# Gathering VectorE's waits in a sorting kernel: fewer semaphore increments ahead of conditional moves and maxima

**Profile.** One profiled execution on the slowest core, in us unless ns is written; L12 is line 12 of the kernel. 1 busy time (PEld: TensorE's weight loads), 2 busy tenths in 40 slices (PEclk: granted clock), 3 DMA queues, 4 the chain that ended last, 5 costly groups with the idle time before them and its releaser, 6 DMA issues. The chain is left out here.

```text
span 7313.0 us, 76698 instructions
## 1 busy us (share of the span) xinstructions
PE 6048.6 (83%) x16985; PEld 3132.3 (43%) x16985; DVE 5625.4 (77%) x6713; ACT 2711.6 (37%) x4185; POOL 3137.3 (43%) x3512
## 2 busy tenths in 40 slices
PE   7989988888787878787878787878787878788888
PEld 5545544444343434343434343434343434344454
DVE  3011012999899989898999898999999999998860
ACT  0000000444444444444444444444444444444341
POOL 2233033545454545354545454545454545454440
PEclk9989999999999989899999899999999999999999
DMA  3355364000000000000000000000000000000101
GB/s 87 115 150 147 116 141 135 20 14 14 14 14 14 14 14 14 14 14 14 14 14 14 14 14 14 14 14 14 14 14 14 14 14 14 14 14 14 59 20 47
DMA packets 118210, 262.95 MB, mean 36 GB/s; under 512 B 39164, under 2 KB 49922, under 8 KB 117682
## 3 DMA queue, kind: packets, MB, share of 16 engines
q1 hardware_dynamic: 70322, 180.18, 6.9%
q0 software_dynamic: 47360, 77.17, 4.7%
HBM read 222.43 MB, written 34.58 MB: 35 GB/s over the span
## 5 line engine op out<-in xcount | busy, mean ns | idle before, releaser
L1107 PE MATMUL mask_ps<-key,neg_ident 125*125 125x480 f32 (+7 forms) x4128 | 1929.0, 588 | 717.8 <-DVE key L1383 711.5
L1309 ACT COPY mask_ps<-key 125x960 f32<-125x960 f32 (+7 forms) x1136 | 952.5, 838 | 1762.8 <-DVE pay L1425 1383.8
L1205 POOL TENSOR_TENSOR pay<-pay_rest,pay 125x360 int32<-125x360 int32 (+11 forms) x1104 | 882.0, 799 | 1472.8 <-DVE pay L1408 1471.0
L1107 PEld LDWEIGHTS mask_ps<-key,neg_ident 125*125 125x125 f32 x4128 | 745.0, 196 | 1680.7 <-DVE key L1383 1203.4
L1408 DVE COPY_PREDICATED pay<-mask_ps,pay 125x480 f32<-125x480 int32 (+5 forms) x1104 | 1229.8, 1114 | 116.8 <-PE mask_ps L1107 80.1
L1198 POOL TENSOR_TENSOR pay_rest<-pay 125x360 int32<-125x360 int32 (+11 forms) x1104 | 878.1, 795 | 812.4 <-DVE pay L1425 512.2
L1374 DVE TENSOR_TENSOR key<-mask_ps,key 125x480 f32<-125x480 f32 (+5 forms) x1104 | 1084.4, 982 | 40.4 <-PE mask_ps L1107 35.0
L1383 DVE TENSOR_TENSOR key<-mask_ps,key 125x480 f32<-125x480 f32 (+5 forms) x1104 | 1087.7, 985 | 8.3
L1107 PE MATMUL mask_ps<-key_top,neg_ident 125*125 125x480 f32 (+3 forms) x1472 | 613.7, 543 | 317.9 <-DVE key_top L1383 303.8
L1425 DVE COPY_PREDICATED pay<-mask_ps,pay_rest 125x600 f32<-125x600 int32 (+9 forms) x1104 | 832.2, 754 | 39.7
L1323 ACT COPY pay_rest<-pay 125x600 f32<-125x600 f32 (+9 forms) x1104 | 678.6, 615 | 425.3 <-DVE pay L1425 232.6
(11 more groups left out here) (178 smaller groups left out, 5855.2 us busy)
## 6 DMA issues: line engine op xcount, KB each, us to landing
w_rel<-L_gnn_W SPq DMA_DIRECT2D x16, 2304.0 KB, 23.4
w_exp<-L_ffn_ed_w SPq DMA_DIRECT2D x16, 2304.0 KB, 8.4
messages_dram<-y_out SPq DMA_DIRECT2D x16, 1875.0 KB
w_exp<-L_ffn_eg_w SPq DMA_DIRECT2D x16, 1152.0 KB, 5.3
w_exp<-L_ffn_eu_w SPq DMA_DIRECT2D x16, 1152.0 KB, 7.8
root_w<-L_gnn_root SPq DMA_DIRECT2D x2, 2304.0 KB
w_exp<-L_ffn_sg_w SPq DMA_DIRECT2D x4, 1152.0 KB, 5.8
w_exp<-L_ffn_su_w SPq DMA_DIRECT2D x4, 1152.0 KB, 8.5
```

The costliest lines, as they stand in the source:

```text
L1107: last = pe.matmul(mask, neg_ident[0:TP, 0:TP], operand, start=False, stop=True, skip_group_check=True)
L1205: pool.tensor_tensor(second, shares(pay_was(u))[1].bitcast(I32), first, ALU.subtract).then_inc(pays_taken, 1)
L1309: act.copy(seed_of(u), compared(u)[0]).then_inc(seeded, 1)
```

**Old kernel.**

- time, median of 3 runs: 7316.7 us (7311.38 to 7317.13)
- profiled execution: 7314.8 us, span 7313.0 us
- VectorE (DVE) busy: 5625.4 us, 77%, 6713 instructions
- TensorE (PE) busy: 6048.6 us, 83%, 16985 matmuls
- ScalarE (ACT) busy: 2711.6 us, 37%
- GpSimd (POOL) busy: 3137.3 us, 43%
- granted TensorE clock, mean: 0.938 of full speed

**Task.**

```python
for i in range(E):                                   # E = 16, K = 384
    gate_feature = hidden_states * pe[i] @ gate_w + gate_b
    gate_weight, gate_idx = jax.lax.top_k(gate_feature, K)
    gate_weight = jax.nn.softmax(gate_weight, axis=-1)
    gathered = jnp.take_along_axis(hidden_states, gate_idx, axis=-1)
    y = y + _moe_mlp(gathered * gate_weight, eg_w[i], eu_w[i], ed_w[i])
```

**Patch.** Ahead of a first conditional move up to three waits, each with an increment behind it, become up to three waits with one increment behind them. The increment between a maximum's waits and the maximum goes, so the maximum carries its waits itself; the same is done for the products at the end of a sort. `second_pays` keeps its wait and its increment.

```diff
@@ -1370,7 +1370,6 @@
                 dve.wait_ge(seeded, i * NU + (u + 1))
                 if s > 0 and (part == 0 or s < APART):
                     dve.wait_ge(mask_made, i * NU + NEEDS[u])
-                    settle(dve, sort_waits)
                 dve.tensor_tensor(results(u)[0], seed_of(u), compared(u)[1], ALU.max).then_inc(maxed, 1)
 
             def smaller_keys(i, u):
@@ -1395,16 +1393,14 @@
                     dve.copy_predicated(first, mask_of(u), row_b)
                 elif s == FLIP:
                     dve.wait_ge(pays_done, i * NU + FIRST[FLIP])
-                    settle(dve, sort_waits)
                     dve.wait_ge(pays_taken, i * SUMS[NU] + SUMS[FIRST[FLIP]])
                     settle(dve, sort_waits)
                     dve.copy_predicated(larger, mask_of(u), second).then_inc(pays_done, 1)
                 else:
                     dve.wait_ge(pay_copied, i * MOVES[NU] + (MOVES[u] + 1))
-                    settle(dve, sort_waits)
                     if SHARED[u]:
                         dve.wait_ge(pays_added, i * SUMS[NU] + (SUMS[u] + 1))
-                        settle(dve, sort_waits)
+                    settle(dve, sort_waits)
                     dve.copy_predicated(larger, mask_of(u), second).then_inc(moved, 1)
 
             def second_pays(i, u):
```

**Estimate beforehand.** VectorE was taken to set the pace in the sort. Late maxima 13 us plus first moves 4 us made about 17 us, taken from 7316.7 us: 7300 us, range 7280 to 7320.

**After the run.** New time over old: 0.9968, so close to no change.

The kernel took 7295.6 us (median of 10 runs, 7291.2 to 7312.4) where the kernel before took 7320.4 us (10 runs, 7311.2 to 7332.1): ratio 0.9968, 95% interval 0.9959 to 0.9978, that is 23 us less by the ratio (25 us between the medians). The profiled execution took 7294.4 us, its span is 7292.5 us; it has 73889 instructions where the one before had 76698, 2809 fewer, all of them semaphore instructions of VectorE (7197 before, 4388 after).

A forecast was written before the change was run, and what follows sets the result against it.

The forecast's parts named there:

- Increments are hidden while the engine works: Early part of the sort, VectorE without holes: increments are passed during the instruction before, so removing them gives nothing.
- An increment ahead of a late maximum costs 0.11 us, 120 times, 13 us: Late maxima waiting for TensorE's mask, on the path: 120 waits each start 0.11 us earlier, 13 us go.
- Two increments ahead of a first move cost 0.22 us where the mask comes last; 4 us in all: First moves on `pay`, 45 mask waits: two increments leave, at most 10 us, 4 counted as the next slot absorbs part.
- The increments that stay keep their price: Second moves, whose wait for the first move stands on an increment: that increment stays and its price, 0.11 us, remains.
- The other side: Late maxima held at their own wait start 0.11 us later at 120 places: 13 us more, 7330 us; slower by over 0.2%: 0.13.

**Why the prediction was right in its time and wrong in its terms.**

The forecast was 7300 us with 7280 to 7320 as its range, 17 us gained; 7295.6 us was measured, 23 us gained (0.9968 of before, 0.9959 to 0.9978).

**Main cause.** What made the kernel faster are the maxima that carry their waits themselves: with that part alone the kernel took 7294.4 us (0.9959), with only the first conditional moves changed 7342.8 us (1.0026). On VectorE's own queue the maxima save about 0.65 us a sort, 10 us in 16 sorts, read from sorts of one kind while TensorE was kept near full clock by filler matmuls. The increment that left the products at the end of a sort adds 0.14 us a sort, 2 us in all (they started 0.17 us behind the reciprocal's end before and 0.04 us after). The rest of the 23 us is put down to TensorE's half-clock stretches, which fell otherwise once VectorE's work had moved by fractions of a microsecond. That share is argued from the runs with fillers and not shown by itself: how the 23 us divide without fillers was not measured, and the two traces don't settle it. Of the 20.5 us between their spans 10.7 us lie in the 14 sorts and 4.3 us in the last one, but 3.8 us ahead of the first sort, where nothing was changed.

- **Increments are hidden while the engine works.** Right where the engine is busy: in the early part a maximum started 0.11 us before its predecessor's end with and without the increment, and putting as many increments back, behind the moves, left the time at 7292.8 us. That the early part gives nothing at all was wrong: two early maxima a sort wait for ScalarE's seed with VectorE idle or nearly so, and gained 0.12 to 0.13 us each.
- **An increment ahead of a late maximum costs 0.11 us, 120 times, 13 us.** This step failed in size. The late maxima gained 0.02 to 0.03 us each, at seventeen places a sort 0.36 us, some 6 us in 16 sorts. The increment had carried both waits in one instruction; without it one wait needs an instruction of its own and only the other goes onto the maximum, so the count stayed at 76698 instructions. The estimate came from another pair, a second move against a minimum, and not from the instruction that was taken away.
- **Two increments ahead of a first move cost 0.22 us where the mask comes last; 4 us in all.** The price was right: 0.19 to 0.21 us were saved at three places a sort with TensorE filled, and two further increments ahead of every first move cost 0.19 us at such places. The term was not: two stalls of 0.35 us a sort, at fixed places of the shorter code, took it back, and with TensorE filled the first moves alone took 7209.7 us against 7208.3 us.
- **The increments that stay keep their price.** Right: second moves still start 0.15 us behind the first.
- **Missing: TensorE's clock.** The prediction treated the wait for a mask as fixed. It is not: after the same 1.11 us of idle time the same six matmuls took 2.20 us at full clock in the kernel before and 3.89 us at half clock in the one with only the first moves changed, and the conditional move behind them waited 1.31 us or nothing. Taking the idle places of TensorE's queue away with matmuls that compute nothing of use cut the kernel before from 7319.3 to 7208.3 us and made the 20 us vanish by which the kernel with only the first moves changed had been slower. The Trainium skill, in TensorE: Matmul & The Clock Gate, section A second HAM failure mode: psum-queue depth-cycling, tells of another kernel in which short idle times between groups of matmuls let the clock swing between its two levels, and says that throughput is lost by it. This case's traces agree, with 0.938 of full clock granted before and 0.974 with the fillers.
- **The other side**, a maximum held longer at its own wait, 7330 us: it didn't come; with TensorE filled and only the maxima changed, no maximum started later than before.

That the 17 us lay so near the 23 us is therefore partly luck: one term was too big, one came to nothing, and the half-clock stretches, to which the rest of the gain is put down, were not in the sum.

Why the clock falls in one sort and not in the next, after 8 us of equal work and idle time, is left open.

**What to carry to other kernels.**

Price a semaphore instruction by what the program holds after the change: two waits that shared one increment may need two instructions again, and only the row behind a wait that ends last can gain. Where TensorE waits in short turns for another engine, look at the granted clock before trusting a difference of some tenths of a per cent: variants that differ by 0.3% may differ by where half-clock stretches fall, and repeating the runs did not average that out here: two kernels 20 us apart over 10 and 15 runs were 1.4 us apart, over 4 runs each, with TensorE's idle turns filled. Fill those turns first, here worth 1.5%, and compare the variants then.

**What the runs showed of the hardware that was not expected.**

- After an idle time of 1.11 us in a row of busy work TensorE fell to half clock in one kernel and not in another; over 84 sorts each microsecond at half clock went with about 0.4 us more of the sort.
- Work added to TensorE made the program faster: 87 matmuls a sort more, 111 us less.
- Effects of two halves of a change did not add: 29 us faster and 20 us slower alone, 23 us faster together.
- Where the first moves had lost increments, VectorE stalled twice a sort by 0.35 us, at the same two instructions in each of 14 sorts, with nothing waited for; with as many increments put back behind the moves the stalls were gone.
